# The first loads of an eight-core attention and FFN kernel: seven tiles and pieces in halves of 256 KB, in a new order

**Profiler page.** How to read it: one execution, slowest core, us unless ns; L and a number is a source line. 1 busy time by engine, 2 the same in 40 slices (tenths; PEclk the granted TensorE clock), 3 DMA queues, 4 the chain that set the end, 5 groups by cost and what they waited for, 6 DMA issues and landing times.

```text
span 429.1 us, 6116 instructions; the slowest of 8 cores (426.1 to 429.1 us)
## 1 busy us (share of the span) xinstructions
PE 417.4 (97%) x2186; PEld 217.9 (51%) x2187; DVE 355.3 (83%) x774; ACT 271.6 (63%) x531; POOL 3.4 (1%) x11
## 2 busy tenths in 40 slices
PE   6899999999999999999999999999999999999996
PEld 2344444454455445555445555554555555556564
DVE  2567998891599999799995989999999988997983
ACT  3536866242346654666636868889888888886720
POOL 1000000000000000000000000000000000000100
PEclk9699999999999999999999999999999999999999
DMA  7955999371726666477760341454454334434701
GB/s 160 343 183 125 317 247 274 99 197 70 171 76 176 200 172 175 124 164 196 183 183 7 98 99 37 117 141 127 120 152 135 107 99 113 130 100 124 218 5 49
DMA packets 18350, 62.36 MB, mean 145 GB/s; under 512 B 2320, under 2 KB 2704, under 8 KB 18320
## 3 DMA queue, kind: packets, MB, share of 16 engines
q1 hardware_dynamic: 18320, 61.98, 52.7%
HBM read 61.45 MB, written 0.52 MB: 144 GB/s over the span
## 4 chain that ended last, share of the span: by engine, by line
PE 88%; DVE 7%; DMA 2%; issue 1%; SPq 0%; ACT 0%; DVEq 0%
PE psum L1028 48%; PE psum L987 14%; PE psum L1105 9%; PE psum L1134 7%; PE psum L1120 6%; DMA v_mem<-in_ctx_t 2%; PE psum L1039 2%; PE psum L1147 1%; DVE w_mem L633 1%; DVE c_mem L904 1%; DVE w_mem L841 1%; PE psum L1059 1%; PE psum L1001 1%; DVE k_mem L633 1%; DVE xa L866 0%
## 5 line engine op out<-in xcount | busy, mean ns | idle before, releaser
L1028 PE MATMUL psum<-w_mem,c_mem 128*128 128x512 f16 x768 | 172.8, 384 | 3.7 <-DVE w_mem L814 3.0
L1028 PEld LDWEIGHTS psum<-w_mem,c_mem 128*128 128x128 f16 x768 | 75.4, 99 | 94.2 <-issue 4.0
L633 DVE SCALAR_TENSOR_TENSOR w_mem<-stage,w_mem 128x1024 f16<-128x1024 f32 x86 | 102.6, 1219 | 3.6 <-ACT w_mem L456 3.0
L456 ACT ACTIVATE w_mem<-stage 128x1024 f16<-128x1024 f32 x86 | 88.5, 1068 | 5.0 <-DMA stage<-in_wblk 4.9
L503 ACT ACTIVATE junk<-psum 128x128 bf16<-128x128 f32 x96 | 25.2, 280 | 51.4 <-PE psum L1028 51.4
L597 ACT ACTIVATE c_mem<-psum 128x512 f16<-128x512 f32 x64 | 34.7, 596 | 21.4 <-PE psum L1120 21.4
L1105 PE MATMUL psum<-k_mem,q_mem 128*128 128x512 f16 x192 | 46.7, 379 | 0.4 <-DVE stat L841 0.3
L841 DVE CUSTOM_DVE_ANT_0 w_mem<-psum,maskt 128x1024 f32<-128x1024 f32 x32 | 39.0, 1220 | 7.7 <-PE psum L1105 4.7
L987 PE MATMUL psum<-w_mem,h_mem 128*128 128x512 f16 x192 | 43.9, 379 | 1.5 <-DVE h_mem L859 0.7
L1028 PE MATMUL psum<-w_mem,ht 128*128 128x512 f16 x192 | 42.9, 379 | 0.0
L904 DVE TENSOR_TENSOR c_mem<-psum,c_mem 128x512 f16<-128x512 f32 x64 | 41.1, 683 | 1.0 <-ACT c_mem L597 0.9
(11 more groups left out here) (156 smaller groups left out, 384.2 us busy)
## 6 DMA issues: line engine op xcount, KB each, us to landing
stage<-in_wblk SPq DMA_DIRECT2D x94, 512.0 KB, 5.2
k_mem<-in_ctx_kn SPq DMA_DIRECT2D x8, 512.0 KB, 6.7
v_mem<-in_ctx_t SPq DMA_DIRECT2D x6, 512.0 KB, 8.5
v_mem<-in_ctx_t SPq DMA_DIRECT2D x4, 256.0 KB, 7.8
stage<-in_wblk SPq DMA_DIRECT2D x4, 256.0 KB, 8.7
stage<-in_wra SPq DMA_DIRECT2D x1, 544.0 KB, 7.0
xa<-in_x SPq DMA_DIRECT2D x1, 512.0 KB, 9.9
stage<-in_lora_b SPq DMA_DIRECT2D x1, 512.0 KB, 6.0
```

The source lines that it names most:

```text
L456: nc.scalar.activation(parts(q, 0), staged(q), ACT.Copy, scale=WSC).then_inc(w_hi, 1)
L633: nc.vector.scalar_tensor_tensor(parts(q, 1), staged(q), WSC, parts(q, 0), ALU.mult, ALU.subtract)\
L1028: ins = nc.tensor.matmul(bank[u % UNIT_BANKS], left, w[r][:, k, :], start=(k == 0 and (l, r) == PASSES[0]), stop=(k == KC - 1 and (l, r) = ...
```

**Starting point.**

| what | value |
| --- | --- |
| timed executions, median of 3 (range) | 497.45 us (430.32 to 501.66) |
| the profiled execution, its own time | 430.89 us |
| its span (slowest core, core 4) | 429.1 us |
| spans of the 8 cores | 427.4, 426.1, 428.3, 428.3, 429.1, 427.4, 427.1, 428.6 us |
| mean granted TensorE clock of the 8 cores | 0.996, 0.999, 1.000, 0.996, 0.992, 0.996, 1.000, 0.992 |
| busy share of the span | TensorE 97%, VectorE 83%, ScalarE 63% |
| chain that ended last | TensorE 88%, VectorE 7%, DMA 2% |
| DMA moved | 62.36 MB, mean 145 GB/s |
| TensorE line 1028 (the units) | 768 matmuls of 128x512 f16, 172.8 us busy |

**Reference program.**

```python
x = x + quantised(layernorm(x)) @ quantised(ctx)                    # a product with fake-quantised operands
x = x + ffn1(layernorm(x))                                          # base weight + LoRA of the top 2 of 8 experts
q, k, v = layernorm(x) @ Wq.T, ctx @ Wk.T, ctx @ Wv.T               # 32 query heads, 8 key/value heads of 128
x = x + softmax(rms(q) @ rms(k).T / sqrt(128) + mask) @ v @ Wo.T
x = x + ffn2(layernorm(x))                                          # router over 64 experts, top 16, rank 8
```

**Patch.**

- The start takes the first halves of ct 0, 1, 2 between the halves of w 0 and 1, then the second halves of the three tiles between those of w 2 and 3. Fourteen loads of 256 KB take the place of eight of 256 KB and three of 512 KB; the bytes are the same.
- ScalarE and VectorE split these fourteen halves in that order.
- TensorE runs chunk 0 and chunk 1 of units 0 and 1 one by one (before: chunks 0 and 1 of unit 0, then of unit 1), then chunks 0 and 1 of unit 2, then chunks 2 and 3 of all three, then chunks 4 to 7 in pairs.
- The quantisation scalars (`qp`) are loaded after context tile 3 rather than before it; the norm weights (`nw`) behind weight piece 8, and their product is formed near unit 9 instead of at the start.

```diff
-STARTS = 2
+STARTS = 4
+FIRST_HALVES = (("ct", 0, 0), ("w", 0, 0), ("ct", 1, 0), ("w", 0, 1), ("ct", 2, 0), ("w", 1, 0), ("w", 1, 1),
+                ("ct", 0, 1), ("w", 2, 0), ("w", 2, 1), ("ct", 1, 1), ("ct", 2, 1), ("w", 3, 0), ("w", 3, 1))
...
+                for kind, n, half in FIRST_HALVES:
+                    cols = start_columns(half)
+                    if kind == "ct":
+                        sp.dma_start(ct_f[n][:, cols], ctx_t[n, :, cols]).then_inc(half_in[kind, n, half], 16)
+                    else:
                         first = n * PIECE + half * PIECE // 2
                         sp.dma_start(staged(n)[:, cols], wblk[ITEMS[0][1], :, first:first + PIECE // 2])\
-                            .then_inc(w_start[n][half], 16)
-                for n in range(STARTS, PIECES):
-                    if n < RING_T:
-                        load_ctx_t(n)
-                    load_w(n)
+                            .then_inc(half_in[kind, n, half], 16)
+                load_ctx_t(RING_T)
                 sp.dma_start(qp[:, :], quant).then_inc(const_in, 16)
-                sp.dma_start(nw[:, :], normw).then_inc(const_in, 16)
-                load_ctx_t(RING_T)
                 load_ctx_t(RING_T + 1)
                 sp.dma_start(xa[:, :], x).then_inc(x_in, 16)
...
                 load_w(8)
+                sp.dma_start(nw[:, :], normw).then_inc(norm_in, 16)
...
+                def first_half(kind, n):
+                    return [x[:2] for x in FIRST_HALVES if not x[2]].index((kind, n)) + 1
...
-                    if u < STARTS and chunks[-1] < KC // 2:
-                        pe.wait_ge(start_lo, 2 * u + 1)
+                    if u < UNIT_BANKS and chunks[-1] < KC // 2:
+                        pe.wait_ge(start_lo, first_half("ct", u))
...
                         if u == 0 and k < 2 * STARTS and k % 2 == 0:
-                            pe.wait_ge(start_lo, k + 2)
+                            pe.wait_ge(start_lo, first_half("w", k // 2))
...
-                early = [(c, u) for c in range(STARTS) for u in range(STARTS)] + \
-                    [(c, u) for c in range(STARTS) for u in range(STARTS, UNIT_BANKS)]
-                for c, u in early + [(c, u) for c in range(STARTS, PIECES) for u in range(UNIT_BANKS)]:
+                early = [(c, u) for c in range(2) for u in range(2)] + [(c, 2) for c in range(2)]
+                for c, u in early + [(c, u) for c in range(2, 4) for u in range(UNIT_BANKS)]:
+                    unit(u, range(c, c + 1))
+                for c, u in [(c, u) for c in range(2, PIECES) for u in range(UNIT_BANKS)]:
                     unit(u, range(2 * c, 2 * c + 2))
```

More of the change, by code:

```diff
@@ L258, in zt_turned @@
             return zt_bank.rearrange("p (k n) -> p k n", k=BC)[:, half * BC // 2:(half + 1) * BC // 2, :]
+        norm_in = sem("norm_in")
         const_in, const_set, x_in, bias_in, mask_in, router_in = (
@@ L264, in build @@
         w_hi, w_lo = sem("w_hi"), sem("w_lo")
-        w_start, ct_start = ([[sem(f"{kind}_start{n}_{half}") for half in range(2)] for n in range(STARTS)]
-                             for kind in ("w", "ct"))
+        half_in = {(kind, n, half): sem(f"{kind}_start{n}_{half}") for kind, n, half in FIRST_HALVES}
         w_scaled, pool_lo = sem("w_scaled"), sem("pool_lo")
@@ L320, in start_columns, with loads_before @@
             return slice(half * PIECE // 2, (half + 1) * PIECE // 2)
-        def loads_before(n, ring):
-            return n // ring + (n % ring >= STARTS)
+        def loads_before(n, ring, starts):
+            return n // ring + (n % ring >= starts)
         def lo_wait(eng, q):
@@ L454, in high @@
                         slot_free(act, ITEMS[item][0])
-                    act.wait_ge(w_in[q % RING_W], 16 * loads_before(q, RING_W))
+                    act.wait_ge(w_in[q % RING_W], 16 * loads_before(q, RING_W, STARTS))
                     nc.scalar.activation(parts(q, 0), staged(q), ACT.Copy, scale=WSC).then_inc(w_hi, 1)
                 def ctx_high(t):
-                    act.wait_ge(ct_in[t % RING_T], 16 * loads_before(t, RING_T))
+                    act.wait_ge(ct_in[t % RING_T], 16 * loads_before(t, RING_T, RING_T))
                     nc.scalar.activation(ctx_tile(0, t), ct_f[t % RING_T], ACT.Copy)\
@@ L555, in divide @@
                     nc.scalar.activation(prob[r], prob[r], ACT.Copy, scale=stat[:, 2, r:r + 1]).then_inc(normed[0], 1)
[L557 to L560, removed]
+                for kind, n, half in FIRST_HALVES:
+                    cols = start_columns(half)
+                    act.wait_ge(half_in[kind, n, half], 16)
+                    if kind == "ct":
                         nc.scalar.activation(ctx_tile(0, n)[:, cols], ct_f[n][:, cols], ACT.Copy)\
                             .then_inc(ct_hi if half else start_hi, 1)
-                        act.wait_ge(w_start[n][half], 16)
+                    else:
                         nc.scalar.activation(parts(n, 0)[:, cols], staged(n)[:, cols], ACT.Copy, scale=WSC)\
                             .then_inc(w_hi if half else start_hi, 1)
[L566 to L569, removed]
                 for t in range(RING_T, CTX_EARLY):
@@ L761, in between @@
                         link(nc.vector.tensor_scalar(xa[:, :], xa[:, :], rs[:, 1:2], None, ALU.add))
+                    if u == PRODUCT - 1:
+                        dve.wait_ge(norm_in, 16)
+                        link(nc.vector.tensor_tensor(wqk[:, :], nw[:, 0:1], nw[:, 1:2], ALU.mult))
+                        link(nc.vector.tensor_scalar(wqk[:, :], wqk[:, :], float(P) ** -0.5, None, ALU.mult))
                     if u == PRODUCT:
@@ L800, in _ @@
                 link(nc.vector.memset(pick[:, :], -BIG))
-                for n in range(STARTS):
-                    for half in range(2):
-                        cols = start_columns(half)
+                firsts = 0
+                for kind, n, half in FIRST_HALVES:
+                    cols = start_columns(half)
+                    firsts += not half
+                    if not half:
+                        dve.wait_ge(start_hi, firsts)
+                    if kind == "ct":
                         if half:
                             dve.wait_ge(ct_hi, n + 1)
-                        else:
-                            dve.wait_ge(start_hi, 2 * n + 1)
                         nc.vector.tensor_tensor(ctx_tile(1, n)[:, cols], ct_f[n][:, cols], ctx_tile(0, n)[:, cols],
                                                 ALU.subtract).then_inc(ct_lo if half else start_lo, 1)
+                    else:
                         if half:
                             dve.wait_ge(w_hi, n + 1)
-                        else:
-                            dve.wait_ge(start_hi, 2 * n + 2)
                         nc.vector.scalar_tensor_tensor(parts(n, 1)[:, cols], staged(n)[:, cols], WSC, parts(n, 0)[:, cols],
                                                        ALU.mult, ALU.subtract).then_inc(w_lo if half else start_lo, 1)
[L816 to L821, removed]
+                dve.wait_ge(const_in, 16)
                 nc.vector.reciprocal(qc[:, 0:1], qp[:, 0:1]).then_inc(qc_done, 1)
@@ L829, in _ @@
                 link(nc.vector.tensor_tensor(qc[:, 6:7], qc[:, 2:3], qc[:, 4:5], ALU.mult))
-                link(nc.vector.tensor_tensor(wqk[:, :], nw[:, 0:1], nw[:, 1:2], ALU.mult))
-                link(nc.vector.tensor_scalar(wqk[:, :], wqk[:, :], float(P) ** -0.5, None, ALU.mult))
                 def add_mask(t):
```

**Estimate beforehand.** Arriving bytes were taken to bound the kernel at the start, TensorE from 13.22 us. From 430.9 us, 1.35 us for six matmuls in early gaps and 1.1 us for the clock came off: 428.4 us, between 426.0 and 431.4.

**Outcome.** New time over old: 0.9981, so close to no change.

| | before | changed |
| --- | --- | --- |
| median of 19 executions | 430.67 us | 429.68 us |
| ratio to before, 95% interval | | 0.9981 (0.9974 to 0.9988) |
| mean end of a core | 427.59 us | 426.42 us |
| mean end of the slowest core | 428.71 us | 427.96 us |
| cores that kept the full clock | 112 of 240 | 82 of 128 |

The account below looks back on a forecast made before the run.

Parts of the forecast that it names:

- a part that was counted as a small cost: Splits in halves, with the moved constants, at the start: cost VectorE under 1 us, which is hidden.
- Moving context tile 1 forward: Before 13.22 us on TensorE: six matmuls of 0.225 us fit into gaps of 1.65 and 0.72 us, 1.35 us off.
- Both terms: Six matmuls in TensorE's early gaps, 1.35 us, and the granted clock kept up by fuller gaps, 1.1 us.
- The slots land as before: Load queue at the start: fourth slot at 10.03 us, fifth at 11.81 us, later ones at the same pace.
- From the gapless start on TensorE is the chain: From 13.22 us TensorE works without a gap, so what it gains at the start should reach the end.
- Fuller gaps keep the clock up: TensorE's clock drop from 12 to 20 us costs 2.75 us; fuller gaps may avoid it, given 40%, 1.1 us.
- The strongest way to the other side: Late last halves and context tile 3 stall TensorE 3 to 4 us, clock still drops: 432.5 us; slower has chance 0.02.
- The slowest of eight cores counts: Across cores: reason, with the unchanged wait until 8.98 us, to give the clock term only 40%, 1.1 us.

**Why the prediction was wrong in size.**

The main cause of the measured 0.8 us is the cutting of context tile 2 and weight pieces 2 and 3 into halves. With that alone, and the old order and constants, the kernel took 0.9979 of the time before (0.9969 to 0.9989); with the full change 0.9981 (0.9974 to 0.9988). The new order and the late constants add nothing to it that can be told from noise.

- *The time will fall by 2.45 us, to 428.4 us, in a range of 426.0 to 431.4 us.* It fell by 0.8 us, to a median of 429.68 us: the direction and the range held, the size was three times too large. That the direction held is in part luck, as the step that was to give most of the gain gave none, and a part that was counted as a small cost gave it all.
- *Moving context tile 1 forward lets six matmuls run in early gaps, 1.35 us off the path.* This step failed. TensorE did work without a gap earlier (12.12 us on the slowest core, 13.22 before). But with all fourteen halves in the old order the kernel took 0.9979 of the time before, and its mean core ended at 426.63 us against 426.42 us with the new order: the order is worth 0.2 us with a standard error of 0.1 to the mean core, and nothing to the slowest (427.84 against 427.96 us). The gaps that the timelines list between the first unit matmul and 13.5 us did shrink, from 1.28 us in the mean of 40 core traces with the old order to 0.72 us in 24 with the new one. But the first unit matmul came as much later, at 10.12 us against 9.61 us (standard error 0.09 each); the prediction held that wait unchanged. And x, issued at 18.3 to 20.7 us instead of about 14.4, made four of eight cores idle 0.35 to 1.16 us near 33 us, 0.44 us in the mean of the eight.
- *Both terms are read from the slowest core of one execution.* That core was not like the others: its early gaps were 2.37 us and the mean of the eight 1.38 us, and the clock cost it 3.4 us against 1.5 us in the mean (the missing share of full clock, added up over stretches of 1 us).
- *The slots land as before, and tile 2 and pieces 1, 2 and 3 are there in time, so TensorE stays dense.* For the changed kernel this held until about 31 us: none of its cores has a listed gap from 13.5 us to there. What failed is the time at which a piece counts as there, and with it the view of the kernel before. The prediction took piece 3 as there at about 20 us, where ScalarE begins to split it (19.88 us on the slowest core); both passes end there only at 22.2 us. In the kernel before, TensorE waited on tile 2 and pieces 1 and 2 for 0.47, 1.13 and 0.79 us on the three cores that kept their clock. A load is of use at its landing plus both passes, and the halves take 1 us off the passes of a first chunk (1.06 + 1.22 us whole, 0.63 + 0.69 us in halves); the first half is also there 1.2 us before the whole was (16.74 against 17.97 us in the mean of eight cores with the halves alone). The prediction counted the halves as a cost of under 1 us on VectorE and nothing else; this is where the real gain was.
- *From the gapless start on TensorE is the chain, so what it gains there reaches the end.* This held: in the two profiled executions the mean core came to the first transposes 1.1 us earlier (43.4 us against 44.4) and ended 1.3 us earlier (426.5 against 427.8).
- *Fuller gaps keep the clock up; 40% of 2.75 us, 1.1 us.* The clock did rise: 64% of the cores kept it full (82 of 128), 47% before (112 of 240). But a fuller clock buys little here. With x issued first and 27 warm-up matmuls instead of 20, 86% kept it full (76 of 88) and the time stayed at 0.9985 (0.9987 with 20): TensorE reached the next late load sooner and waited there. What the rise was worth in the changed kernel itself was not measured apart; the halves alone give the whole gain with no rise of the clock that can be told from noise. A term for the clock cannot be added to a term for the waits that follow it.
- *The strongest way to the other side: the last pieces in halves come late, context tile 3, held until tile 0's second half is split, comes late too, and TensorE stalls for 3 to 4 us.* The halves did not come late: with them alone both chunks of piece 2 were ready earlier, by 2.2 and 0.7 us in the mean. A wait of this kind was real, but it was that of context tile 4 for tile 1's second half, and it struck x, the load behind it, whose issue moved from about 14.4 us to 19.7 us in the mean; it cost 0.44 us and not 3 to 4. Moving x ahead made the 2 KB of quantisation scalars the late load instead (VectorE waited 1.3 to 1.7 us for them on all cores), and the time did not fall (0.9987).
- *The slowest of eight cores counts.* Right, and underrated: the mean core gained 1.17 us, the slowest 0.75 us. In the changed kernel a core that lost its clock once ended at 427.02 us and one that did not at 426.05 us, 0.97 us apart; before it was 0.46 us (427.69 and 427.23). Taking the waits for loads away helps the cores that kept their clock most, and so spreads the cores; with the halves alone the two groups were 1.03 us apart, and 0.30 us in the kernel before that ran beside it.

What stays open: why the first weight half is ready later with the new order (ScalarE began to split it at 8.64 us in the mean of eight cores, 8.22 before, though it is the second load in both); what the late constants alone cost later in the kernel (ratio 1.0013, 1.0003 to 1.0022); and the shares of tile 2 and of the pieces in the gain.

**What to carry to other kernels.**

Where an engine waits for a load, count the landing and every pass over it before the first use. Cutting the load in two takes half of each pass off the wait, and the first half may land earlier than the whole; the bytes of the second need not. When loads are reordered at the start of a queue, follow the waits that later issues make on them, down to the smallest load that an in-order engine needs; here x, 2 KB of scalars and a context tile each left TensorE idle for 0.9 to 1.2 us on some core. When several terms end in the same wait, take one of them and not the sum. Read the terms from all eight cores, and for a time that the slowest core sets, take less than the mean core gains.

**What the runs showed of the hardware.**

- A load of 2 KB took 6.7 to 8.9 us from issue to landing over the eight cores with x and a tile of 512 KB ahead of it in the queue (7.67 us on core 1), 4.7 to 6.5 us in the changed kernel, where x stands behind it, and 7.5 to 10.0 us in the kernel before, where it is issued at 8.3 to 8.8 us behind the eleven first loads. So its place in the queue set the time, at the same size.
- Seven more warm-up matmuls raised the share of cores that kept the full clock from 56% (49 of 88) to 86% (76 of 88), with real work beginning at 10.1 us in both.
- The first weight half, second in the queue in every kernel, was ready 0.5 us later (first unit matmul at 10.12 us against 9.61) in the kernels whose third load came from another context tile instead of the second half of the same one. That this is the cause was not shown.
- Half of a load of 512 KB began to be split 1.2 us before the whole would have (16.74 against 17.97 us in the mean of eight cores), and the other half 0.3 us after (18.30 us).
